# Mask differences of a state-space scan: two matmuls over 32 rows in place of sixteen over 128 rows

**Profiler page.** The page is one execution under the profiler, slowest core; times in us unless marked ns, Lnnn a source line. Parts: engine busy times, 40 slices in busy tenths (PEclk is TensorE's granted clock), DMA queues, the critical chain, the costliest instruction groups (busy, mean ns, idle before and its releaser), DMA issues.

```text
span 4663.5 us, 72581 instructions; the slowest of 8 cores (4644.7 to 4663.5 us)
## 1 busy us (share of the span) xinstructions
PE 4399.0 (94%) x23412; PEld 2066.0 (44%) x23412; DVE 2362.8 (51%) x3515; ACT 1477.8 (32%) x2580; POOL 1654.5 (35%) x1547
## 2 busy tenths in 40 slices
PE   5999999999999999999999399999999999989994
PEld 2444454445545545455454044444444444433341
DVE  0157667666676666766664333343333333233345
ACT  0034555555545555455453311112121111100000
POOL 6023434333343334333333011124441444144453
PEclk9999999999999999999999599999999999999997
DMA  9555555655555555555432977768884767477774
GB/s 135 94 111 105 98 107 108 111 107 96 110 108 108 98 109 108 106 105 101 89 76 57 148 197 186 196 188 245 231 250 150 235 214 232 152 238 247 245 239 156
DMA packets 413166, 698.67 MB, mean 150 GB/s; under 512 B 121176, under 2 KB 264664, under 8 KB 379992
## 3 DMA queue, kind: packets, MB, share of 16 engines
q1 hardware_dynamic: 302872, 407.70, 31.9%
q0 software_dynamic: 45408, 168.87, 23.7%
q10 hardware_dynamic: 64512, 117.47, 7.1%
HBM read 667.66 MB, written 245.42 MB: 196 GB/s over the span
## 4 chain that ended last, share of the span: by engine, by line
PE 90%; DMA 5%; SPq 2%; issue 1%; DVE 1%; POOL 1%; another core or an unknown queue 0%; ACT 0%; DVEq 0%; ACTq 0%; POOLq 0%
PE PS L574 47%; PE PS L665 35%; DMA AR<-wu_bf 2%; PE PS L624 1%; PE PS L623 1%; SPq L500 1%; DMA AR<-xt 1%; DMA out_fm<-AR 1%; PE PS L660 1%; PE PS L638 1%; PE PT L613 1%; PE PS L683 1%; PE PS L644 1%; PE PS L632 1%; SPq L499 1%
## 5 line engine op out<-in xcount | busy, mean ns | idle before, releaser
L574 PE MATMUL PS<-AR 128*128 128x512 bf16 x10240 | 2263.6, 380 | 58.7 <-DMA AR<-xt 58.7
L665 PE MATMUL PS<-AR 128*128 128x512 bf16 x8192 | 1831.9, 383 | 97.4 <-DVE AR L972 97.4
L574 PEld LDWEIGHTS PS<-AR 128*128 128x128 bf16 x10240 | 997.4, 98 | 1229.0 <-issue 75.8
L665 PEld LDWEIGHTS PS<-AR 128*128 128x128 bf16 x8192 | 794.8, 98 | 1099.1 <-issue 182.1
L911 DVE SCALAR_TENSOR_TENSOR AR<-AR 128x256 f32<-128x256 bf16 x1152 | 693.3, 609 | 178.1 <-ACT AR L715 95.5
L1155 POOL TENSOR_TENSOR AR<-AR 128x512 f32<-128x512 f32 x248 | 364.6, 1470 | 1180.5 <-ACT AR L805 1180.5
L1006 DVE TENSOR_TENSOR AR<-PS,AR 128x512 f32<-128x512 f32 x256 | 176.9, 691 | 1084.4 <-PE PS L665 1084.2
L805 ACT ACTIVATE AR<-AR 128x512 f32<-128x512 f32 x256 | 161.3, 630 | 1197.6 <-DVE AR L1006 1189.5
L1130 POOL TENSOR_TENSOR AR<-AR 128x512 f32<-128x512 f32 x128 | 162.0, 1266 | 824.3 <-DVE AR L954 810.4
L849 DVE CAST AR<-PS 128x512 bf16<-128x512 f32 x320 | 219.1, 685 | 290.2 <-PE PS L574 289.5
L926 DVE TENSOR_SCALAR AR<-PS 128x512 f32<-128x512 f32 x256 | 165.0, 686 | 386.5 <-PE PS L624 386.3
(11 more groups left out here) (120 smaller groups left out, 2855.3 us busy)
## 6 DMA issues: line engine op xcount, KB each, us to landing
AR<-wu_bf SPq DMA_DIRECT2D x96, 1024.0 KB, 7.1
AR<-win_t POOLq DMA_DIRECT2D x80, 1024.0 KB, 8.5
AR<-wo_bf SPq DMA_DIRECT2D x64, 1024.0 KB, 7.2
wo_bf<-wout_t POOLq DMA_DIRECT2D x32, 1024.0 KB, 16.1
wu_bf<-wup_t POOLq DMA_DIRECT2D x32, 1024.0 KB, 16.1
AR<-xt SPq DMA_DIRECT2D x128, 256.0 KB, 7.0
r_sp<-AR ACTq DMA_DIRECT2D x128, 256.0 KB, 7.2
AR<-r_sp SPq DMA_DIRECT2D x128, 256.0 KB, 7.6
```

Of the source, the lines that this page charges most:

```text
L574: mm = e.matmul(ps[0:128, 0:TT], wtile(i)[:, dc * 128:(dc + 1) * 128], xsl(it, dc), start=(dc == 0), stop=(dc == 31))
L665: mm = e.matmul(ps[0:128, 0:TT], w[:, dc * 128:(dc + 1) * 128], ysl(tt, dc), start=(dc == 0 and mat == 0), stop=(dc == 31))
```

**Starting point.**

- time, median of 3 runs: 4678.7 us (4675.83 to 4968.97)
- span of the profiled execution (core 0, the slowest; the others 4644.7 to 4656.6): 4663.5 us
- busy: TensorE, VectorE, ScalarE, GpSimd: 94%, 51%, 32%, 35%
- mean granted TensorE clock, core 0: 0.974
- chain that ended last: TensorE 90%, DMA 5%
- projection matmuls of the first stage (L574), 10240: 2263.6 us busy, 58.7 us idle ahead of them, for the input
- mask matmuls (L623, L624), 1024 each: 219 ns each, first at 293.1, last at 2527.0 us
- store of 128 KB to yn_sp, median from issue to landing (900 to 1100 us): 3.2 us
- data moved in the 40 slices: 57 to 250 GB/s

**Computes.**

```python
dt_p = softplus(dt + dt_bias); A = -exp(A_log); dA = exp(dt_p * A)
def step(state, inp):
    dA_t, dtx_t, B_t, C_t = inp
    state = state * dA_t[..., None, None] + dtx_t[..., None] * B_t[:, :, None, :]
    y_t = einsum('bhpn,bhn->bhp', state, C_t)
    return state, y_t
...
x = layernorm(x + mixer(x))
x = layernorm(x + ffn(x))
```

**Change tried.** The upper and lower halves of a group's 8 heads are 16 rows. For each unit the new kernel holds a matrix of 32 rows by 1024 columns: in rows 0 to 15 each head's halves lie in that head's own 128 columns and the rest is zero; rows 16 to 31 are fixed and hold -1 in the columns of their head. The weights, 32 rows by 128, hold ones in rows 0 to 15 and the 16 halves in rows 16 to 31. Two matmuls of 512 columns give the differences of all 8 heads. The matrices are made in memory (spr_sp): SyncE first writes zeros over all 4.2 MB of it, after a wait for the last quarter of the input, then 32 transfers copy and spread the halves, and two loads for each unit bring rows 0 to 15 of the matrix and rows 16 to 31 of the weights, in two buffers by turns. GpSimd loads the fixed rows.

```diff
...
     cst_in = din("cst_in", 128, 512)
+    ind_in = din("ind_in", 16, 1024)
     hbc_sp = dint("hbc_sp", CONV, HP, BF16)
+    hl_sp = dint("hl_sp", 128, L, BF16)
+    spr_sp = dint("spr_sp", 16 * 8 * NCH, 1024, BF16)
     tab_sp = dint("tab_sp", 4 * 128, 8 * GW, F32)
...
     epsc = f32v(O_C + 2400, 1)
-    O_ID2, O_NID2 = O_C + 2432, O_C + 2560
     cw_s = f32v(O_C + 2688, 192)
...
     t_a2 = f32v(O_A2, 512)
-    zero = bfv(O_HBC, 192)
+    zero = bfv(O_HBC, 1024)
 
...
 
-    def hl(c):
-        return bfv(O_HL + c * 256, 128)
-    def head_col(byte, h):
-        return bass.AP(ar16, byte // 2 + h, [[2 * ARENA_F32, 128], [0, 128]])
+    O_SP, O_LW = O_HL, (O_PH + 58496, O_C + 6080)
+    sp = [bfv(O_SP + 2048 * i, 1024, 0, 32) for i in range(2)]
+    lw = [bfv(O_LW[i], 128, 0, 32) for i in range(2)]
 
...
     d_yn = [sem(f"d_yn{i}") for i in range(2)]
+    d_sp = [sem(f"d_sp{i}") for i in range(2)]
+    d_zf, d_hl, d_ind = sem("d_zf"), sem("d_hl"), sem("d_ind")
     d_gt = [sem(f"d_gt{i}") for i in range(4)]
...
     steps += [(t_tab + 13 + 2 * k, 1, ("F", k)) for k in range(NCH // 4)]
+    steps += [(t_tab + 22, 1, ("hl",)), (t_tab + 25, 1, ("sp", 0)), (t_tab + 25, 1, ("sp", 1))]
+    steps += [(t - 5.5, 1, ("sp", u)) for u, t in enumerate(t_unit) if u >= 2]
     steps += [(t_tab + 24, 1, ("tab", 0)), (t_first + 1, 1, ("hb", 0)), (t_first + 1.1, 1, ("hb", 1))]
...
+        e.wait_ge(d_x[NT - 1][3], 16 * 8)
+        e.dma_start(bass.AP(spr_sp, 0, [[8 * GW // 64 * 1024, 128], [1024, 8 * GW // 64], [1, 1024]]),
+                    bfap(O_HBC, [[0, 8 * GW // 64], [1, 1024]])).then_inc(d_zf, 16)
         for kind, *n in steps:
...
                     e.dma_start(rows(tab_sp, 8 * GW, q * 128, 128, 0, 8 * GW), t).then_inc(d_tst, 16)
+            elif kind == "hl":
+                e.wait_ge(v_hl, NCH // 4)
+                e.wait_ge(d_zf, 16)
+                for g in range(8):
+                    for k in range(2):
+                        src = (64 * k + 8 * g, 8)
+                        e.dma_start(rows(hl_sp, L, 16 * g + 8 * k, 8, 0, L),
+                                    bfv(O_HL, L, *src)).then_inc(d_hl, 16)
+                        e.dma_start(bass.AP(spr_sp, (g * NCH * 16 + k * 8) * 1024,
+                                            [[1024 + 128, 8], [16 * 1024, NCH], [1, 128]]),
+                                    bass.AP(ar16, src[0] * 2 * ARENA_F32 + O_HL // 2,
+                                            [[2 * ARENA_F32, 8], [128, NCH], [1, 128]])).then_inc(d_hl, 16)
+            elif kind == "sp":
+                u, = n
+                g, c, r = u // NCH, u % NCH, u % 2
+                if u == 0:
+                    e.wait_ge(d_hl, 16 * 32)
+                if u >= 2:
+                    e.wait_ge(PA.sem, PA.at(u - 2, "m1"))
+                e.dma_start(bfv(O_SP + 2048 * r, 1024, 0, 16), rows(spr_sp, 1024, u * 16, 16, 0, 1024)).then_inc(
+                    d_sp[r], 16)
+                e.dma_start(bfv(O_LW[r], 128, 16, 16), rows(hl_sp, L, 16 * g, 16, c * 128, 128)).then_inc(d_sp[r], 16)
             elif kind == "tab":
...
                     e.wait_ge(d_zero, 16)
+                    e.wait_ge(d_zf, 16)
                 if kb >= 2:
...
             e.wait_ge(d_row[i], 16)
-            e.wait_ge(v_cst, 7 + i)
+            e.wait_ge(v_cst, 3 + i)
             n = csrc[i][1]
             e.matmul(PSG[0:128, 0:n], onesrow, crow[i], start=True, stop=True).then_inc(p_cst, 1)
-        e.wait_ge(v_cst, 11)
+        e.wait_ge(v_cst, 7)
         e.wait_ge(d_wdt, 16)
...
                 if u == 0:
-                    e.wait_ge(v_hl, NCH // 4)
                     e.wait_ge(VB.sem, VB.at(0, "S"))
+                    e.wait_ge(d_ind, 32)
+                    e.wait_ge(g_cst, 4)
+                e.wait_ge(d_sp[u % 2], 32 * (u // 2 + 1))
                 e.wait_ge(a_conv, 6 * (kb + 1))
...
                         e.wait_ge(VA.sem, VA.at(u - 1, f"min{jb}"))
-                    for j4 in range(4):
-                        h = g * 8 + jb * 4 + j4
-                        o = (PSC, PSD)[jb][0:128, j4 * 128:(j4 + 1) * 128]
-                        e.matmul(o, head_col(O_ID2, h), hl(c), start=True, stop=False)
-                        mm = e.matmul(o, hl(c), head_col(O_NID2, h), start=False, stop=True)
-                    mm.then_inc(PA.sem, 1)
+                    e.matmul((PSC, PSD)[jb][0:128, 0:512], lw[u % 2], sp[u % 2][:, jb * 512:(jb + 1) * 512],
+                             start=True, stop=True).then_inc(PA.sem, 1)
             elif kind == "Y":
...
         e.tensor_copy(id128b, cst[:, 128:256]).then_inc(v_cst, 1)
-        for p in (0, 64):
-            e.tensor_copy(bfv(O_ID2, 64, p, 64), cst[p:p + 64, 128 + p:192 + p]).then_inc(v_cst, 1)
-            e.tensor_scalar(bfv(O_NID2, 64, p, 64), cst[p:p + 64, 128 + p:192 + p], -1.0, None,
-                            ALU.mult).then_inc(v_cst, 1)
         e.tensor_copy(selTb, selTf).then_inc(v_cst, 1)
...
                 e.wait_ge(a_dt, NT)
-                e.wait_ge(v_cst, 11)
+                e.wait_ge(v_cst, 7)
                 e.tensor_tensor(f32ap(O_T[1], [[GW, 8], [8, NCH], [1, 8]]), f32ap(O_T[1], [[GW, 8], [8, NCH], [1, 8]]),
...
                 e.memset(epsc, 1e-5).then_inc(g_cst, 1)
+                for i in range(2):
+                    e.memset(bfv(O_LW[i], 128, 0, 16), 1.0).then_inc(g_cst, 1)
             if it == NT - 2:
...
         for kind, *n in steps:
-            if kind == "w":
+            if kind == "hl":
+                e.wait_ge(d_hl, 16 * 32)
+                for i in range(2):
+                    e.dma_start(bfv(O_SP + 2048 * i, 1024, 16, 16), rows(ind_in, 1024, 0, 16, 0, 1024)).then_inc(d_ind, 16)
+            elif kind == "w":
                 i, = n
...
         cst_in=consts,
+        ind_in=np.tile(-np.kron(np.eye(8, dtype=np.float32), np.ones((1, 128), np.float32)), (2, 1)),
     )
...
     in_maps = [dict(common, xt=np.ascontiguousarray(x[b].T)) for b in range(B)]

...
```

**After the run.** Run time went up by 2.9%.

The changed kernel takes 4808 us (4808.01 and 4808.71 us; the execution that was profiled 4821.52), against 4675.83 and 4678.70 us before: ratio 1.0289, 95% interval 1.0274 to 1.0304. The prediction was 4665 us, range 4640 to 4695, so the change is slower where a small gain was expected. Executions in which the cores of one die ran at a lower clock are left out of every comparison, and so is such a die of a profile.

What follows compares the result with a forecast made beforehand. TensorE was taken to bound the kernel where the change acts; masks -57, start +38 and spread of the halves +5 summed to -14 us, so 4665 us, range 4640 to 4695.

Steps and rivals of the forecast that it cites:

- TensorE bounds the scan, and time taken from it leaves the end: Scan interleaved with input projection: TensorE busy 700.00 of 700.00 us, so work removed there shortens the kernel unless new waits appear.
- The new loads, issued 9.7 us ahead, need not be waited for: Scan: per-unit loads issued 5.5 steps, about 9.7 us, ahead, against 3.2 us for landing a 128 KB store; no wait.
- A rival that was given little: Scan: per-unit loads come 1 us late each, time near 4790 us; given little chance, no number of its own.
- The masks save 0.45 us a unit, 57 us: Scan: sixteen mask matmuls holding TensorE 0.89 us become two taking 0.44; 0.45 us saved in each of 128 units.
- The start loses 38 us: Start: stores wait behind last input and zero write, evacuation stops TensorE until near 191; dt ends at 214, not 176.41.
- the spread of the halves 5: After the start: the burst spreading the halves, with weight loads queued behind it on GpSimd, may cost 5 us.
- The rest of the kernel was taken to be unchanged: Stages outside the scan and the start: the forecast sum has no term for them.

**Why the prediction was wrong.**

**The main cause of the measured outcome: the new loads land too late in one unit in six or seven, and most of these waits also lower TensorE's clock.** The changed kernel is 2.9% slower, some 130 us. On its eight cores TensorE waits 51 to 79 us for the units' loads from memory (17 to 21 times), and the scan, from the first to the last mask matmul, is longer by more than these waits. The trials that show the cause read the scan's result with plain loads in place of transposing ones, which concerns only the stage behind the scan. In that form, with the loads issued 17 steps ahead of their use in place of 5.5 and nothing else changed, the scan fell from 2288 us (median of the cores) to 2201.0 us on every core, the waits were gone, and the ratio to the kernel before fell by 0.0208, 97 us. The 32-row matmuls and the traffic of the loads do not cost that time: both were still there.

Point by point:

- *TensorE bounds the scan, and time taken from it leaves the end.* Right. With the loads issued early enough the scan was 32.8 us shorter than before the change (2233.8 to 2201.0), with VectorE busy 491 of 700 us.

- *The new loads, issued 9.7 us ahead, need not be waited for, because a 128 KB store lands in 3.2 us.* This step failed, and the outcome with it. The real lead was even a little longer (11 us in a unit that then idled 8.16 us) and the median landing about as assumed (3.4 us), but a load that has to be there for every unit is sized by its slowest landing, here 18.8 us. All 23 loads from hl_sp that took over 8 us on core 5 were issued while a 1 MB weight tile and a 1 MB weight copy were in flight, and 22 of them landed within 2.1 us behind the copy; those issued with no transfer of GpSimd in flight took at most 5.3 us. The trace before showed both large transfers (8.6 and 16.2 us median, from 900 to 1100 us), but the step took its landing time from the stores alone. That the large transfers delay the small ones is read from these landings; no run moved them. The Trainium skill, "DMA: Bandwidth & Descriptors", section "Issuing engines are not separate DMA queues", says that transfers issued by different engines run on the same 16 DMA engines and interleave; the small loads that landed with the copy agree.

- *A rival that was given little: the loads 1 us late in each unit, and the time near 4790.* This was nearly the outcome, though not in that shape: not a little in each unit, but up to 8.2 us in about 20 of 128. The wait is not the whole price either. A unit that idled 8.16 us then needed 12.05 us for matmuls that otherwise took 9.61. On core 5 the scan was 119 us longer than the 2201.0 us without waits, of which 78.6 us were waits. The other 41 us, 2 us a wait, are matmuls at the lower clock: in that scan the granted clock was 0.50 for 102.4 us, 23.9 of them inside waits, and half of the remaining 78.5 us is 39. With the early loads the clock was 1.00 throughout the scan. The Trainium skill, "TensorE: Matmul & The Clock Gate", section "HAM oscillation — how this bites in real kernels", describes this, a wait for a DMA after which the next matmuls start at the lower clock; this trace agrees in 15 of the 21 waits.

- *The masks save 0.45 us a unit, 57 us.* The size was off: 0.26 us a unit, 33 us. That sixteen overlapping matmuls hold TensorE for 0.89 us and not for sixteen times 0.22 was right. But the two new ones were priced at the projection's pace, 0.44 us. In the trace they hold TensorE for 0.69 us from the start of the matmul ahead of them to that of the one behind, where a start 0.06 us after the former and 0.44 for themselves would be 0.50. About 0.1 us more goes ahead of the pair (600.68 to 600.84 on core 5) and 0.1 behind it (from the pair at 600.84 to 601.37). The kernel before has this price in its own trace: its single 32-row matmul of 512 columns among those of 128 rows in the up projection starts 0.31 us after the one ahead, and the next 0.32 us after it, at a pace of 0.22.

- *The start loses 38 us, and the spread of the halves 5.* The mechanism was right, and the sum of 43 met the 42.7 us by which the first mask matmul came later (medians of the cores). The closeness is partly luck, for the parts were off and their errors cancelled. The last input landed at 171.1 to 174.0 us and not by 167.50; the zero write took 14 us (4.2 MB, some 300 GB/s) and not 20. So TensorE went on after its stop at 186.5 to 189.8 us where 191 was forecast, and the matmuls of the dt projection behind it came 34.4 us later than before. The other 8.3 us were lost behind the 32 transfers of the spread, for which 5 had been put, and there TensorE waited for an evacuation (3.3 to 6.6 us a core, where it did not wait before) and not for weight loads. With the loads early and the zero write also put behind the twelfth store of a projection result, the last dt matmul started at 186 us in place of 213, and the time fell by a further 0.0067 of the kernel before, 31 us.

- *The rest of the kernel was taken to be unchanged.* It was not: from the first matmul of the up projection to the end it is 28.7 us longer (1069.6 to 1098.3), with no instruction of it changed. That the cores left the scan up to 45 us apart is not the reason: with the loads early they left it within 4 us of each other and the stage still took 1088 to 1105 us. Where the memory tensors lie has a large part in it. With the loads early and the zero write late the stage took 1100 us (median); with the two new tensors also declared behind all the others 1083, against 1078 in the kernel before with plain loads. The stores of 256 KB to h1f_sp landed in 5.9 to 8.1 us in the first case (median of each core), in 3.6 to 4.6 in the second and in 3.4 to 4.8 in the third. The two tensors alone, idle in the kernel before, brought them to 5.4 to 6.4 us and cost some 15 us of the time. Why the place matters was not looked at. The runs with the tensors last and with none were on another chip than the others, so the size (10 to 20 us) is less sure than the direction, and the rest of the 28.7 us stays open.

The forecast of -14 us, corrected by what was measured: masks -33, start 43, late loads with their clock 99 (2299.8 against 2201.0), last stage 29, the rest -1: 137 us. The four stretches, as medians of the cores of one execution, give 136; the times of the slowest cores differ by some 130.

**What to carry to other kernels.**

A transfer that must be there for every unit is issued ahead by the slowest landing of its stretch, not by the median of transfers of its size; look up what else is in flight when it is issued, above all large transfers of another queue. A wait on a TensorE that is otherwise full costs its length and the slow matmuls behind it, here 2 us a wait. When the store or load that frees a buffer is behind new work on its issuing engine, follow the buffers to the engine that will stop: here that gave the stop and its engine, and its end within 5 us.

**What was not expected of the hardware.**

- A pair of 512-column matmuls over 32 rows among matmuls over 128 rows holds TensorE for about 0.2 us more than its columns at the projection's pace, and in the kernel before a single one does the same (0.31 and 0.32 us to its neighbours at a pace of 0.22). In the trace after, the weight loads do not run ahead: those of the pair begin at 600.83 us with the pair at 600.84, and the next one over 128 rows begins with its matmul at 601.37, where in the kernel before a projection's weight load began 0.06 us ahead of its matmul (574.66 and 574.72). No run took the reason apart.
- Declaring two tensors of 4.7 MB together ahead of the others went with longer landings of unchanged transfers in a later stage: on each core, the stores of 256 KB to h1f_sp had medians of 3.4 to 4.8 us without them or with them declared last, and of 4.6 to 8.1 us with them ahead (over the cores of a run 3.7 to 3.9 against 5.6 to 6.5).
